# Three far-query projections replaced by a second reading of the near queries' PSUM bank

**Profile.** One profiled execution on the slowest core, in us unless ns is written; L12 is line 12 of the kernel. 1 busy time (PEld: TensorE's weight loads), 2 busy tenths in 40 slices (PEclk: granted clock), 3 DMA queues, 4 the chain that ended last, 5 costly groups with the idle time before them and its releaser, 6 DMA issues.

```text
span 274.8 us, 7747 instructions; the slowest of 8 cores (272.9 to 274.8 us)
## 1 busy us (share of the span) xinstructions
PE 252.7 (92%) x3014; PEld 190.1 (69%) x3040; DVE 228.3 (83%) x676; ACT 200.0 (73%) x376; POOL 83.7 (30%) x105
## 2 busy tenths in 40 slices
PE   8899899999999999997899798969999999999994
PEld 4576677776577766763567575746777769987893
DVE  3476999998789999998967879898778658877974
ACT  2378999887999889958486446445667788976980
POOL 6153003000014006435999624333346002200000
PEclk9999999999999999999999999999999999999999
DMA  7995000000000000000000000000000000000000
GB/s 142 242 342 178 4 1 2 2 0 2 1 2 0 4 2 0 4 0 2 0 4 2 1 2 4 0 2 2 1 2 2 2 4 2 0 4 19 2 2 19
DMA packets 3219, 6.94 MB, mean 25 GB/s; under 512 B 240, under 2 KB 1904, under 8 KB 3184
## 3 DMA queue, kind: packets, MB, share of 16 engines
q1 hardware_dynamic: 3184, 6.45, 8.3%
HBM read 6.19 MB, written 0.26 MB: 23 GB/s over the span
## 4 chain that ended last, share of the span: by engine, by line
PE 50%; DVE 26%; ACT 9%; issue 6%; DMA 5%; SPq 4%; DVEq 0%; ACTq 0%
DVE mid_lo L723 7%; PE PS L1288 7%; DMA stage_km<-w 5%; PE PS L1270 5%; PE PS L506 4%; PE PS L490 4%; PE PS L508 4%; PE PS L509 4%; ACT shared L616 4%; PE PS L491 4%; PE PS L489 3%; PE PS L1273 3%; DVE X L733 3%; PE PS L1234 3%; DVE shared L1403 2%
## 5 line engine op out<-in xcount | busy, mean ns | idle before, releaser
L616 ACT ACTIVATE shared<-PS,par 128x512 f32<-128x512 f32 (+1 forms) x128 | 73.0, 599 | 7.1 <-PE PS L491 4.9
L723 DVE TENSOR_TENSOR mid_lo<-shared,mid_hi 128x512 bf16<-128x512 f32 (+1 forms) x96 | 69.6, 732 | 9.9 <-ACT mid_hi L623 4.5
L1316 ACT ACTIVATE PT<-PS 128x512 f32<-128x512 f32 x80 | 45.1, 596 | 31.5 <-PE PS L1273 18.9
L506 PE MATMUL PS<-weights,mid_hi 128*128 128x128 bf16 x384 | 66.0, 219 | 0.8 <-DVE X L733 0.8
L508 PE MATMUL PS<-weights,mid_hi 128*128 128x128 bf16 x384 | 65.9, 219 | 0.0
L509 PE MATMUL PS<-weights,mid_lo 128*128 128x128 bf16 x384 | 65.9, 219 | 0.0
L619 ACT ACTIVATE mid_hi<-PS,par 128x512 bf16<-128x512 f32 x64 | 47.1, 736 | 0.0
L490 PE MATMUL PS<-t_lo,weights 128*128 128x512 bf16 (+1 forms) x128 | 41.7, 326 | 1.1 <-issue 0.5
L491 PE MATMUL PS<-t_hi,weights 128*128 128x512 bf16 (+1 forms) x128 | 41.7, 326 | 0.0
L489 PE MATMUL PS<-t_hi,weights 128*128 128x256 bf16 (+1 forms) x115 | 36.9, 321 | 3.8 <-ACT shared L616 1.9
L506 PEld LDWEIGHTS PS<-weights,mid_hi 128*128 128x128 bf16 x384 | 37.6, 98 | 3.1 <-DVE X L733 1.0
(11 more groups left out here) (169 smaller groups left out, 464.1 us busy)
## 6 DMA issues: line engine op xcount, KB each, us to landing
stage_km<-w SPq DMA_DIRECT2D x8, 512.0 KB, 12.7
par<-p SPq DMA_DIRECT2D x1, 904.5 KB, 13.1
X<-x SPq DMA_DIRECT2D x2, 256.0 KB, 7.5
c<-k SPq DMA_DIRECT2D x1, 297.0 KB, 3.2
out<-X SPq DMA_DIRECT2D x2, 128.0 KB, 2.0
par<-p SPq DMA_DIRECT2D x1, 236.5 KB, 5.5
```

Of the source, the lines that this page charges most:

```text
L506: pe.matmul(o, m_h, w2_hi[:, e, ht, :], start=(ht == 0 and t == 0), stop=False, skip_group_check=True)
L616: act.activation(units_of(n, c, q, ht, ht + 1)[:, 0, :], bank[ht][:, 0:width], ACT.Relu, bias=b1[:, HT * e + ht:HT * e + ht + 1]).then_inc ...
L723: dve.tensor_tensor(lo, units, hi, ALU.subtract).then_inc(f["lo_dve"], 1)
L1316: act.activation(PT[:, i % RING, :, :], bank[4 + i % 2].rearrange("p (j q) -> p j q", j=4), ACT.Exp).then_inc(a["exp_done"], 1)
```

**Old kernel.**

- median of 3 runs: 277.64 us (276.64 to 278.85)
- profiled execution, its own time: 276.54 us
- its span, slowest core (core 2): 274.8 us
- spans of the 8 cores: 272.9 to 274.8 us
- granted TensorE clock: 0.994 to 1.000 on every core
- busy: TensorE, VectorE, ScalarE, GpSimd: 252.7, 228.3, 200.0, 83.7 us
- TensorE, VectorE, ScalarE idle in the span: 22.1, 46.5, 74.8 us
- chain that ended last: PE 50%, DVE 26%, ACT 9%, issue 6%, DMA 5%

**Task.**

```python
q = (x @ Wq).reshape(b, s, h, hd).transpose(0, 2, 1, 3)
k = (x @ Wk).reshape(b, s, h, hd).transpose(0, 2, 1, 3)
v = (x @ Wv).reshape(b, s, h, hd).transpose(0, 2, 1, 3)
dist = jnp.clip(jnp.abs(r[None, :] - r[:, None]), 0, CLIP)      # CLIP = 16
a_k = rel_emb[dist]
scores = jnp.einsum('bhqd,bhkd->bhqk', q, k) * a_k              # then the causal mask
attn = jax.nn.softmax(scores / np.sqrt(hd), axis=-1)
ctx = jnp.einsum('bhqk,bhkd->bhqd', attn, v)
return ctx @ Wo + bo                                            # ctx is put back in (b, s, d) first
```

**Modification.** For head groups 0, 1 and 2 the far queries no longer have three matmuls and a bank of their own. PROJ puts the far query right behind the near query of its group; ScalarE reads the near queries' bank twice (the second time with a scale, `far_neg`), and VectorE reads it twice. Their order in the program moves: three projections each are placed in e = 5 and e = 6, none in e = 7, three behind the last expert as before. VectorE's near pass waits until ScalarE has made both high parts. ScalarE gains one instruction on a 128 x 1 tile. The fourth group is left as it was.

```diff
@@ projections in the second chunk, TensorE
-                        if e >= 5:
-                            attn_pe_project(pe, 2 * (e - 5))
+                        if 5 <= e < 7:
+                            attn_pe_project(pe, 3 * (e - 5))
...
-                    if c and n == 1 and e >= 5:
-                        attn_pe_project(pe, 2 * (e - 5) + 1)
+                    if c and n == 1 and 5 <= e < 7:
+                        attn_pe_project(pe, 3 * (e - 5) + 1)
@@ ScalarE
-                        if e >= 5:
-                            attn_act_project(act, 2 * (e - 5))
-                            attn_act_project(act, 2 * (e - 5) + 1)
+                        if 5 <= e < 7:
+                            for i in range(3 * (e - 5), 3 * (e - 4)):
+                                attn_act_project(act, i)
@@ VectorE, before and after the addition of the expert before
-                        if e >= 5:
-                            attn_dve_project(dve, 2 * (e - 5))
+                        if 5 <= e < 7:
+                            attn_dve_project(dve, 3 * (e - 5))
...
-                    if (n, c) == (1, 1) and e >= 5:
-                        attn_dve_project(dve, 2 * (e - 5) + 1)
+                    if (n, c) == (1, 1) and 5 <= e < 7:
+                        attn_dve_project(dve, 3 * (e - 5) + 1)
+                        attn_dve_project(dve, 3 * (e - 5) + 2)
@@ act_attention_weights
+                act.activation(far_neg[:], rel[:, CLIP:CLIP + 1], ACT.Identity, scale=c1[:, K1["qneg"]])
@@ order and banks
-            PROJ += [(KEY_ODD, g), (FAR, g), (NEAR, g)]
+            PROJ += [(KEY_ODD, g), (NEAR, g), (FAR, g)]
...
-        PROJ_BANKS = (7, 6, 7, 6, 7, 6, 7, 4, 5, 7, 4, 6, 5)
+        PROJ_BANKS = (7, 6, 6, 7, 6, 6, 7, 5, 5, 7, 4, 6, 5)
@@ attn_pe_project
+            if what == FAR:
+
+                return
...
-            w = {FAR: 0, NEAR: 1}.get(what, 2)
+            w = 1 if what == NEAR else 2
+            uses = 2 if what == NEAR else 1
...
-            pe.matmul(bank[b], wa_hi[:, w, g, :], t_lo[:, cols], start=False, stop=True).then_inc(a["pr_full"], 1)
-            reader[b] = (a["pr_done"], i + 1)
+            pe.matmul(bank[b], wa_hi[:, w, g, :], t_lo[:, cols], start=False, stop=True).then_inc(a["pr_full"], uses)
+            reader[b] = (a["pr_done"], i + uses)
@@ attn_act_project
+            if PROJ[i][0] == FAR:
+
+                act.activation(pr_hi[:, i % PBUF, :], bank[proj_bank(i)], ACT.Identity, scale=far_neg[:],
+                               bias=c1[:, K1["qbias"]]).then_inc(a["pr_hi"], 1)
+                return
@@ attn_dve_project
-            dve.wait_ge(a["pr_hi"], i + 1)
+            dve.wait_ge(a["pr_hi"], i + 2 if what == NEAR else i + 1)
...
+            if what == FAR:
+                dve.scalar_tensor_tensor(out=QF[:, g, :], in0=src, scalar=rel[:, CLIP:CLIP + 1], in1=hi,
+                                         op0=ALU.mult, op1=ALU.add).then_inc(a["pr_done"], 1)
+                return
```

More of the change, by code:

```diff
@@ L56, in columns @@
     return out, at
-K1, K1_ALL = columns(("ident", P), ("shift", 320), ("neg", P), ("qlo", 1), ("klo", 1), ("klo0", 1), ("qbias", 1),
+K1, K1_ALL = columns(("ident", P), ("shift", 320), ("neg", P), ("qlo", 1), ("klo", 1), ("klo0", 1), ("qbias", 1), ("qneg", 1),
                      ("kbias", 1), ("pad", 1), ("order", EXPERTS), ("head", 4))
@@ L79, in consts @@
     c[:, K1["qbias"]] = 1.0 * (r == 26)[:, None]
+    c[:, K1["qneg"]] = -1.0 * ((r >= HD) & (r < 2 * HD))[:, None]
     klo = 1.0 * ((r == 24) | (r == 25)) - ((r >= 2 * HD) & (r < 3 * HD))
@@ L159, in build @@
         A, A0 = sb("A", [P, BAND]), sb("A0", [P, BAND])
+        far_neg = sb("far_neg", [P, 1])
         sq_far, rel_diff, keep = sb("sq_far", [P, 1]), sb("rel_diff", [P, CLIP]), sb("keep", [P, 1])
@@ L977, in attn_act_project @@
                 act.wait_ge(a["pr_done"], i + 1 - PBUF)
-            bias = c1[:, K1["qbias" if PROJ[i][0] in (FAR, NEAR) else "kbias"]]
+            if PROJ[i][0] == FAR:
+                act.activation(pr_hi[:, i % PBUF, :], bank[proj_bank(i)], ACT.Identity, scale=far_neg[:],
+                               bias=c1[:, K1["qbias"]]).then_inc(a["pr_hi"], 1)
+                return
+            bias = c1[:, K1["qbias" if PROJ[i][0] == NEAR else "kbias"]]
             act.activation(pr_hi[:, i % PBUF, :], bank[proj_bank(i)], ACT.Identity, bias=bias).then_inc(a["pr_hi"], 1)
@@ L988, in attn_dve_project @@
             what, g = PROJ[i]
-            dve.wait_ge(a["pr_hi"], i + 1)
+            dve.wait_ge(a["pr_hi"], i + 2 if what == NEAR else i + 1)
             src, hi = bank[proj_bank(i)], pr_hi[:, i % PBUF, :]
-            if what in (FAR, NEAR):
-                dst = QF[:, g, :] if what == FAR else QB[:, g, :]
-                dve.scalar_tensor_tensor(out=dst, in0=hi, scalar=c1[:, K1["qlo"]], in1=src,
+            if what == FAR:
+                dve.scalar_tensor_tensor(out=QF[:, g, :], in0=src, scalar=rel[:, CLIP:CLIP + 1], in1=hi,
+                                         op0=ALU.mult, op1=ALU.add).then_inc(a["pr_done"], 1)
+                return
+            if what == NEAR:
+                dve.scalar_tensor_tensor(out=QB[:, g, :], in0=hi, scalar=c1[:, K1["qlo"]], in1=src,
                                          op0=ALU.mult, op1=ALU.add).then_inc(a["pr_done"], 1)
```

**After the run.** New time over old: 1.0031, so close to no change.

The changed kernel takes 278.12 us (median of 20 runs, 276.98 to 280.00) against 277.38 us before (median of 20). The ratio is 1.0031, with a 95% interval of 1.0019 to 1.0043: about 0.9 us slower, where 0.4 us faster was forecast. The time lies inside the stated range and within 1%, but it moved the other way.

The account below looks back on a forecast made before the run. TensorE and VectorE were taken to bound the last three experts of the first feed-forward together. TensorE's 1.3 us is swallowed by VectorE's list; 0.4 us was allowed from GpSimd: 277.64 - 0.4 = 277.2 us, range 276.1 to 278.3.

Parts of the forecast that it names:

- TensorE's 1.3 us: Last three experts, first feed-forward: two removed projections of 0.65 us each could let TensorE end 1.3 us sooner.
- VectorE's list: Around expert 7: same items, new order, last addition as before; up to 0.7 us gained if GpSimd slows subtractions less.
- Only the last quarter of the last down product: End of expert 7: this quarter follows the low-part subtractions, which end 1.3 us later, and ends near 118.5 us.
- The strongest way to the slower side: Expert 7: passes and near pass's wait delay low parts, TensorE waits longer than it saved; 278.9 us, no own chance.
- ScalarE's extra passes: Experts 5 and 6: ScalarE's extra pass fits in its idle time.

**Why the forecast of a small gain was wrong.**

**The main cause of the measured slowdown is the new place of the passes, not the sharing of the bank.** With three projections each in experts 5 and 6 and none in expert 7, VectorE needs 22.45 us from `t_lo`, the subtraction that ends the attention's input for the first 512 tokens, to the layer norm of the second half on every core, where it needed 22.00. Putting the passes back to two per expert (the old places), with the far queries still made from the near bank, made it 21.17 us and brought the time from 1.0031 to 0.9998 of before, and with three unread matmuls beside it to 0.9983. The changed kernel with the same three unread matmuls stayed at 22.46 us and 1.0029, and with all nine removed matmuls put back unread at 22.45 us and 1.0035.

Point by point:

- *TensorE and VectorE both bound the stretch, so most of TensorE's 1.3 us is swallowed by VectorE.* Right, and more than all of it was lost. TensorE's saved time turned into 1.5 us of waiting between 112 and 120 us.
- *VectorE's list keeps every item and so its length; the far and near passes only change places; between 0 and 0.7 us is gained, if GpSimd slows less of it.* This is the step that failed. The items are the same, but not their durations, and the sign of the term was wrong. From profile to profile, in expert 6 the stretch from the first subtraction to the pass behind the small band instructions shrank from 5.42 to 4.95 us (-0.47), in expert 7 the subtractions grew from 3.26 to 3.95 us (+0.69), and 0.2 us was added before the last addition. A subtraction of expert 7 takes 0.68 us alone and 1.38 to 1.52 us when it meets GpSimd's copy; one of four met it before, two do now, and none did with the old places. For the changed kernel the rows give when GpSimd starts: 2.2 us before expert 7's first subtraction, where it was 0.16 us behind it before and is again with the old places. Why one subtraction was slow before and none with the old places, at the same start of GpSimd, is less sure: the high part that the fourth one reads ended 0.03 us ahead of it before and 0.68 us with the old places. The Trainium skill, page "SBUF — State Buffer", section "Who interferes with whom", says that a VectorE instruction with two SBUF inputs contends with a GpSimd instruction that reads SBUF, that the first to come holds the port for its whole length, and that one with at most one SBUF input, outside the 2-port perf modes, doesn't contend. The rows agree: the subtractions have two inputs in SBUF and are slowed, the query passes and additions with one input in PSUM take 0.73 and 0.26 us apiece whether GpSimd copies or not. The exception counts: a copy within SBUF, with one input, took 1.06 us beside GpSimd instead of 0.21. No kernel was run in which only GpSimd's copies were moved or dropped, so the split of the 0.45 us, and GpSimd as its cause, are read from rows; that the places of the passes cost the 0.45 us as a whole is shown by the run with the old places.
- *Only the last quarter of the last down product would follow the subtractions.* Wrong: the lengthened subtractions are the first two, so three quarters were left when the second ended, from 116.40 to 118.6 us.
- *The strongest way to the slower side was that the two passes and the near pass's double wait hold back the low parts of expert 7.* Half right. They were held back, but VectorE didn't stand idle before a near pass. They were held back by order and by GpSimd. TensorE stood for 0.84 and 0.62 us in the last down product, about what it had saved.
- *The time of ScalarE's extra passes fits in its idle time.* Right in sum, but its place counts. Counted from `t_lo`, ScalarE's last high part of expert 7 was ready after 17.0 us before, 17.6 us in the changed kernel (three projections' high parts in expert 6) and 16.4 us with the old places (one there). In the changed kernel no subtraction waited for it, as the order and GpSimd had put them later still; before, the fourth subtraction began 0.03 us after it.
- *The 128 x 1 instruction had no term in the sum.* It costs 0.19 us on every core, at a place where ScalarE is busy 4.00 us of 4 afterwards. Moved to GpSimd, the 0.19 us was gone from the trace; the time of that run (1.0035) is too coarse to show it.
- *TensorE's clock had no term either.* With fewer matmuls the clock fell to half near 127 us on three of eight cores; with three unread matmuls back near 123 us it did not, and the time was still 1.0029. So it is no main cause of the slowdown.

The sum of what is shown on every core is 0.45 + 0.19 = 0.64 us. The measured loss is 0.0031 x 277.38 = 0.86 us, with an interval of 0.5 to 1.2. The two agree within the interval; 0.2 us is left. With the three unread matmuls, which took the falls near 127 us away, the ratio was 1.0029, 0.06 us less, so the runs don't separate a share of the clock from zero. The same sum for the old places gives a gain of 0.83 - 0.19 = 0.64 us; measured were 0.47 us with the three unread matmuls (interval 0.1 to 0.8) and 0.06 us without them (a loss of 0.5 to a gain of 0.6), where two of eight executions were long, on cores whose mean clock was 0.981.

**What to carry to other kernels.**

When an engine's list of instructions is only reordered, don't sum it with the durations it had: look at which instructions share a port with another engine, and where that engine's work starts after the move. By the rows here, the instruction that releases the other engine is best right ahead of those that don't collide with it, or so late that the colliding ones have begun. Taking work from TensorE gave nothing with the passes in their new places; the same change was 0.3% slower with its passes in two experts, and level (0.9998, or 0.9983 with three unread matmuls) with them in three. Before a "tiny" instruction is added to an engine that is full, count it: 0.2 us for 128 numbers here.

**What the runs showed of the hardware that I had not expected.**

TensorE's clock fell without a long pause. On core 0 of the changed kernel, TensorE was busy 1.36 of the 2 us from 122, 1.31 of the 2 us from 124, its longest wait from 118 us on was 0.69 us (0.84 us from 100 us on), and at about 126.7 us it went to half clock until 130. The timeline of TensorE shows the matmuls of 512 columns from there on:

```profile
127.82 0.63 PE L950 MATMUL PS<-t_hi,wa_hi 128*128 128x512 bf16 x1
128.25 0.63 PE L951 MATMUL PS<-t_hi,wa_lo 128*128 128x512 bf16 x1
128.68 0.63 PE L954 MATMUL PS<-t_lo,wa_hi 128*128 128x512 bf16 x1
```

They start 0.43 us apart, against 0.22 us at full clock. The Trainium skill, page "TensorE: Matmul & The Clock Gate", section "Wait — 56ns, not 53.3ns?", gives 426.7 ns and 215.7 ns from start to start for 512 columns at the two levels; the trace agrees. Core 3 of the same run did the same instructions with the same waits and kept its full clock, so it differs from core to core in one execution. From the layer norm to the end, cores of all eight profiles needed 154.5 to 154.8 us with no fall, 155.4 to 155.7 us with only the later one near 185 us, and 155.7 to 156.5 us with both; every core that fell near 127 us also fell near 185 us. The extra price of the first fall is thus 0 to about 1 us on its core, and only the slowest core of eight is measured.

GpSimd can be held off as well as hold off: with VectorE's subtractions 0.6 us apart and begun first, its four copies took 6.22 us instead of 4.48 us (the first alone 3.23 us), and VectorE lost nothing. In the kernel before, with the same starts to 0.01 us, GpSimd's first copy was done after 2.63 us, inside the fourth subtraction, at a price of 0.84 us for VectorE (1.52 against 0.68). There the fourth's input from ScalarE was ready only 0.03 us before it began, a pause too short to show on VectorE's timeline.
